# A fused convolution, projection and attention kernel: the load of each sample's mixing matrix moved in GpSimd's order

**Profiler page.** The page is one execution under the profiler, slowest core; times in us unless marked ns, Lnnn a source line. Parts: engine busy times, 40 slices in busy tenths (PEclk is TensorE's granted clock), DMA queues, the critical chain, the costliest instruction groups (busy, mean ns, idle before and its releaser), DMA issues. The chain is left out here.

```text
span 2649.7 us, 36654 instructions
## 1 busy us (share of the span) xinstructions
PE 2493.8 (94%) x13455; PEld 2160.4 (82%) x13455; DVE 1861.9 (70%) x2763; ACT 1063.9 (40%) x1477; POOL 548.2 (21%) x880
## 2 busy tenths in 40 slices
PE   6899999899999999679999999999969999999998
PEld 5779999788788787568788887888858999999997
DVE  4466998766776775566867767768675767767766
ACT  2233444333444443334444444444443444444443
POOL 0010443242554544442101102011011000000000
PEclk8789999899999999789999999999988999999999
DMA  5787999776877877567867768668564444444343
GB/s 196 223 289 250 379 384 389 264 254 221 295 272 255 295 260 247 187 212 236 280 252 252 264 230 289 233 231 290 204 227 160 150 163 164 149 164 163 147 166 119
DMA packets 194248, 623.11 MB, mean 235 GB/s; under 512 B 27176, under 2 KB 37904, under 8 KB 180272
## 3 DMA queue, kind: packets, MB, share of 16 engines
q1 hardware_dynamic: 139248, 412.35, 44.9%
q0 software_dynamic: 41056, 142.03, 15.9%
q10 hardware_dynamic: 13824, 67.12, 6.2%
HBM read 434.33 MB, written 186.55 MB: 234 GB/s over the span
## 5 line engine op out<-in xcount | busy, mean ns | idle before, releaser
L1160 PE MATMUL bank<-kh,proj_ah 128*128 128x512 f32 x1072 | 429.9, 401 | 33.1 <-DVE kl L1016 17.9
L1160 PE MATMUL bank<-kl,proj_ah 128*128 128x512 f32 x1072 | 428.0, 399 | 0.0
L1160 PE MATMUL bank<-kh,proj_al 128*128 128x512 f32 x1072 | 427.3, 399 | 0.0
L1322 PE MATMUL bank<-wts,att_zh 128*128 128x288 f32 x2048 | 364.8, 300 | 0.6 <-DVE att_zl L1507 0.6
L1160 PE MATMUL bank<-kh,ah 128*128 128x512 f32 x720 | 286.0, 397 | 25.1 <-DVE kl L1016 10.6
L1322 PEld LDWEIGHTS bank<-wts,att_zh 128*128 128x128 f32 x2048 | 301.2, 190 | 3.7 <-DVE att_zl L1507 1.0
L1160 PE MATMUL bank<-kh,al 128*128 128x512 f32 x720 | 285.5, 397 | 0.0
L1160 PE MATMUL bank<-kl,ah 128*128 128x512 f32 x720 | 285.2, 396 | 0.0
L1160 PEld LDWEIGHTS bank<-kh,proj_ah 128*128 128x128 f32 x1072 | 204.2, 190 | 87.0 <-DVE kl L1016 21.7
L1016 DVE TENSOR_TENSOR kl<-kr,kh 128x1024 fp32r<-128x1024 f32 x220 | 272.7, 1246 | 0.5
L1160 PEld LDWEIGHTS bank<-kh,proj_al 128*128 128x128 f32 x1072 | 204.0, 190 | 50.1
(11 more groups left out here) (248 smaller groups left out, 4960.8 us busy)
## 6 DMA issues: line engine op xcount, KB each, us to landing
proj_ar<-scr_ca SPq DMA_DIRECT2D x134, 512.0 KB, 4.9
kr<-scr_kt SPq DMA_DIRECT2D x124, 512.0 KB, 6.4
kr<-in_kernel SPq DMA_DIRECT2D x92, 512.0 KB, 5.3
ar<-scr_ca SPq DMA_DIRECT2D x88, 512.0 KB, 5.1
fr_xb<-in_xph SPq DMA_DIRECT2D x32, 1024.0 KB, 8.8
scr_ca<-fr_sums SPq DMA_DIRECT2D x16, 2048.0 KB, 13.1
scr_z<-proj_zo ACTq DMA_DIRECT2D x64, 512.0 KB, 4.6
att_yz<-scr_yz POOLq DMA_DIRECT2D x32, 1024.0 KB, 5.1
```

Of the source, the lines that this page charges most:

```text
L1160: mm = pe.matmul(out[:, :], lhs[s % NSLOT][:, kc, :], rhs[f % 2][:, kc, :], start=(ph in (0, 4, 5) and kc == 0 and lhs is a_hi_t and rhs i ...
L1322: mm = pe.matmul(u_ps[h][:, 0:HW], lhs[:, k, :], wts[:, k, w, h * HW:(h + 1) * HW], start=(k == 0 and lhs is zh and w == 0), stop=(k == KC ...
```

**Old kernel.**

| | before |
|---|---|
| time, median of 3 runs (lowest to highest) | 2651.13 us (2650.28 to 2651.15) |
| the profiled execution's own time | 2651.41 us |
| its span | 2649.7 us |
| granted TensorE clock, mean | 0.962 |
| TensorE matmul busy | 2493.8 us (94%) |
| VectorE busy | 1861.9 us (70%) |
| ScalarE busy | 1063.9 us (40%) |
| GpSimd busy | 548.2 us (21%) |
| loads of the mixing matrices | 64, first issued at 492.2 us, last at 1960.7 us |

**Reference program.**

```python
def reference(x, cond_128, ...):
    # grouped 9-tap convolution plus a context term, then a dense layer with LoRA terms, added to x
    x = x + L0_ffn(L0_cond(x, cond_128, ...))
    # L1_cond: per sample, a 128x128 matrix mixes the channels
    #   att = softmax(mlp(embedding));  agg_w = einsum('bk,koi->boi', att, weight)
    #   out = einsum('boi,bih->boh', agg_w, x) + agg_b
    # L1_ffn: retrieval attention over 512 slots, gated, added to its input
    x = x + L1_ffn(L1_cond(x, cond_128, ...))
    return x
```

**Patch.**

`load_ag` leaves its place behind the stores of a step and goes to the head of the step. It is called for the sample that completes four steps later instead of two; for the last eight samples it remains two steps ahead. The waits inside `load_ag` stay as they are, and so do the two buffers.

```diff
+        def matrix_at(slot):
+
+            for m in fin_at(slot + 2):
+                if m >= NFIN - 8:
+                    yield m
+            for m in fin_at(slot + 4):
+                if 2 <= m < NFIN - 8:
+                    yield m
+
...
             for s in range(NSTEP + 4):
                 g, rel = min(s // STEPS_G, NGRP - 1), s % STEPS_G
+                for m in matrix_at(s):
+                    load_ag(m)
                 if s < NSTEP:
                     if rel == 0:
                         load_ax(g, 0)
                         load_b(g)
...
                     sums_load((s - 8) // 3)
                 for m in use_at(s):
                     store(m)
-                for m in fin_at(s + 2):
-                    if m >= 2:
-                        load_ag(m)
                 if s >= 10 and s % 3 == 1 and (s - 10) // 3 < 32:
                     sums((s - 10) // 3)
```

**Predicted.** The prediction took TensorE to bound the kernel, with a GpSimd ring costing it time from 1060 to 1220 us. From about 2651 us, 40 us saved, less a few for the sums, gave 2613 us, range 2602 to 2630.

**Effect.** The edit saved 2.7% of the run time.

The changed kernel takes 2581.44 us (2578.10 to 2582.95, four runs) against 2651.14 us (2650.28 to 2655.84) in the same session: a ratio of 0.9732, with a 95% interval of 0.9715 to 0.9749.

The account below looks back on a forecast made before the run.

Parts of the forecast that it names:

- a ring through three engines: Projection, 1060 to 1220 us: sums between store and next matrix load make a sample take 26.4 us; about 45 us lost.
- The turn that the prediction took apart: Same stretch: 12.5 us from store at 1104.09 to load at 1116.55, next store 10.6 us after the load.
- the size: Stretch from 1060 to 1220 us: its 493 matmuls take 120 us instead of 160, 40 us saved.
- a few that the sums might take back: The sums, on GpSimd's own chain, may take a few us of the saving back.
- The yardstick: The stretch would run like the one before it: 160 us for 660 matmuls, or 0.242 us each.
- the waits at the heads of groups: At group heads some waits may shrink too; no size given.
- its 45 us: 1060 to 1220 us: 493 matmuls took 160 us, need 115 at 0.234 each; lost in gaps and lower clock.
- The rival: GpSimd's sums set the stretch's pace, ScalarE's wait only moves, time stays about 2651 us; chance of same 0.05.

**Why the prediction was wrong.**

**The cause was named rightly.** The kernel before lost its time in a ring through three engines: a matrix load on GpSimd, the split of the matrix on ScalarE, the split and the use of the product on VectorE, the store on GpSimd, then, in GpSimd's fixed order, the sums (combinations of kernel tiles for the second half of the columns) and their transfers, and only then the next matrix load. In the third of the eight groups of eight samples a turn took 26.4 us, while the matmuls of a sample need about 19. With the loads four steps ahead the ring spans two samples and stops binding: successive loads are 18.9 us apart, ScalarE's waits for the matrix in the stretch from 1060 to 1220 us fall from 65.5 to 2.0 us, and TensorE issues 690 matmuls there instead of 493. The turn that the prediction took apart, 10.6 us from load to store and 12.5 from store to load, adds up to 23.1 us and not to 26.4: it was the shortest of three (23.1, 29.0, 27.0). Nothing hung on that, since half of the longest, 14.5 us, is still under 19.

That this is the cause, and not that loads come too late for their transfers, is shown by moving the sums alone by one step, with the loads left as they were: the time stayed (ratio 1.0002, 0.9988 to 1.0015), while ScalarE's waits for the matrix left the third group (80.5 us before, 7.0 then) and appeared in the first (8.7 before, 74.1 then). A stall that follows the sums is made by what stands between store and load.

**The step that failed is the size.** The prediction valued the loss in one stretch alone, 1060 to 1220 us, and set the gain at 40 us, less a few that the sums might take back; it was 69.7. Two terms were too small.

- *The yardstick and the edges of the stretch.* After the change the stretch was to run like the 160 us ahead of it, 660 matmuls or 0.242 us each. But the ring was already turning there: after the change the same 160 us hold 694. The undisturbed pace is 0.231 us (866 matmuls in 200 us), and the stretch reached 0.232. Within the window this is a small part, 45.5 us instead of 40. The larger part is that the third group's loss began before 1060 us. Counted by samples, the third group gave 54.2 us: the changed kernel led by 8.4 us at the last sample of the second group and by 62.6 at the first of the fourth. With the loads moved for that group alone the kernel gained 49.6 us (44 to 56 by the interval).
- *The other groups.* The prediction called the rest of the projection nearly free of gaps, and said of the waits at the heads of groups only that some may shrink, with no figure. About 15 us came from there. In the kernel before, the load of the fifth sample of a group stood behind eight loads of LoRA terms; in the second group these took 4.4 us and ScalarE then waited 4.94. With only the third group's loads moved the kernel took 2598.45 us, and with all but the last eight issued four steps ahead from the old place, behind the stores, 2583.16 in the same session: the other groups are worth 15.3 us.

The sum should have been made from the pace of a stretch that nothing disturbs, over the whole projection. Added up over windows from 480 to 1800 us, the changed kernel issues 299 more matmuls by the same moments, and 299 at 0.231 us are 69 us, the whole gain; 102 of them lie outside the stretch that was looked at.

**The clock was a term of its own.** TensorE's busy time fell by 25.8 us with no matmul taken out, while the median matmul of the costliest shape stayed as it was, at 394 ns: what went were the slow ones. In the kernel before, for one, TensorE stood still for 7.97 us up to 1071.54, and its granted clock then was at the lower of its two levels (windows ahead of the gap, in it and behind it: length, busy us and instructions of PE, PEld, DVE, ACT and POOL, then clock, DMA share, GB/s):

```profile
1055.00:1063.50 8.50, 8.43 (x36) 6.21 (x34) 1.85 (x3) 1.79 (x3) 1.63 (x4) 1.00 0.99 371
1063.50:1071.50 8.00, 0.07 (x1) 0.00 (x0) 1.30 (x2) 3.56 (x5) 2.08 (x4) 0.71 0.36 122
1071.60:1076.40 4.80, 4.80 (x12) 3.73 (x13) 4.74 (x8) 4.22 (x5) 0.21 (x1) 0.50 0.00 2
```

12 matmuls took 4.8 us where 36 had taken 8.5: behind the gap the clock is 0.50, 1.2 instead of 2.4 GHz, and 12 matmuls cost some 2 us more than at 0.231. The prediction had this in its 45 us, by counting matmuls instead of idle time. The Trainium skill, in the page "TensorE: Matmul & The Clock Gate" (section on what is actually happening), says that the throttled clock is the default state and that activity releases it; the row with 0.50 behind the gap agrees.

**The range was too narrow.** It reached to 2602 us, a gain of 49, which is less than the loss of the one stretch at the undisturbed pace (45.5 us) with that of the 160 us ahead of it (7.9 us) added. The rival, that the sums' own chain sets the pace and nothing is gained, did not come: after the change GpSimd still waits for the sums' transfers (6.04 us ahead of the loads at 1048.01), but that wait now stands beside TensorE's work: from 900 to 1220 us TensorE waits 0.4 us in all.

**Of the two parts of the change, the distance is enough.** With the loads four steps ahead but left in the old place, behind the stores of a step, the kernel took 2583.16 us (ratio 0.9751, 0.9729 to 0.9773; the whole change 0.9732, 0.9715 to 0.9749). At the head of the step but two steps ahead it took 2602.38 us (0.9827): the sums are still in the ring, only the wait for their transfers and the next issue are out of it, and the third group gave back 29 us of its 54. Outside the third group the new place alone was enough: there it gave back 16 us, about as much as the whole change. With it the load stands ahead of the LoRA loads; how the 15 us divide between these and other waits was not measured.

**What to carry to other kernels.**

When an engine waits for a transfer, ask first what stands ahead of that transfer's issue in the issuing engine's order, and follow it round: if the way leads back to the same load of the next sample, the length of the ring divided by the samples that it spans is the pace that it allows, and a second sample of distance takes the ring's share down by half. Here 26.4 us a sample became 18.9, where TensorE's own work sets the pace. To size the gain, count the units of work done by a given moment against the pace of a stretch that has no idle time at all, over the whole stage, and not within the window in which the loss is easiest to see.

**What was not expected of the hardware.**

GpSimd's adds of the sums (128x128, float32), which stand behind a store in its order, took three times as long beside VectorE's work. In the kernel before, with VectorE busy (start, length, work):

```profile
1130.34 1.41 POOL L894 TENSOR_TENSOR proj_tq<-proj_tq 128x128 f32<-128x128 f32 x1
1131.83 1.32 POOL L896 TENSOR_TENSOR proj_tq<-proj_tq 128x128 f32<-128x128 f32 x1
```

```profile
1130.22 1.22 DVE L1010 TENSOR_TENSOR proj_al<-proj_ar,proj_ah 128x1024 fp32r<-128x1024 f32 x1
1131.35 1.49 DVE L1016 TENSOR_TENSOR kl<-kr,kh 128x1024 fp32r<-128x1024 f32 x1
```

and in the changed kernel, where VectorE was idle from about 1093.6 to 1095.72 us:

```profile
1093.83 0.46 POOL L905 TENSOR_TENSOR proj_tq<-proj_tq 128x128 f32<-128x128 f32 x1
```

The add takes 0.46 us alone and 1.3 to 1.4 us beside VectorE operations with two operands. Both of VectorE's operations shown run beside an add: the first kept to 1.22 us, the median of its kind over the kernel, and the second took 1.49. Of the four adds of a turn, the second and third had medians of 1.32 and 1.44 us in the kernel before and 0.46 in the changed one. A store is released by VectorE's add of the product, so in the ring the sums right behind the store met VectorE as it took up the work that had piled up. That the ring grew by it is likely but not shown: what it would be without that was not tried. The Trainium skill, in the page "SBUF — State Buffer" (section on who interferes with whom), states that a VectorE instruction with two inputs in SBUF contends with a GpSimd instruction that reads SBUF; these rows, 1.41 us beside VectorE and 0.46 without it, agree.
